# Small extra products of TensorE ahead of three waits for x, and a store issued from another queue

**Profile.** How to read it: one execution, slowest core, us unless ns; L and a number is a source line. 1 busy time by engine, 2 the same in 40 slices (tenths; PEclk the granted TensorE clock), 3 DMA queues, 4 the chain that set the end, 5 groups by cost and what they waited for, 6 DMA issues and landing times.

```text
span 241.5 us, 1834 instructions
## 1 busy us (share of the span) xinstructions
PE 188.4 (78%) x768; PEld 71.6 (30%) x768; DVE 102.0 (42%) x130; ACT 12.3 (5%) x17; POOL 0.2 (0%) x4
## 2 busy tenths in 40 slices
PE   0063636729389979599999999999999999989930
PEld 0010111202124322234343333333444433326610
DVE  1005505142250052210111133777788887786840
ACT  0000000000000002150033012000000000000000
POOL 0000000000000000000000000000000000000000
PEclk9999967575779999889999999999999999999996
DMA  7999999999999999999999999999999999999997
GB/s 272 434 434 434 434 434 434 432 434 434 410 459 434 391 429 417 447 427 442 402 426 434 426 432 427 432 423 427 428 432 418 429 432 425 419 433 425 436 419 320
DMA packets 7063, 101.89 MB, mean 422 GB/s; under 512 B 784, under 2 KB 912, under 8 KB 1680
## 3 DMA queue, kind: packets, MB, share of 16 engines
q1 hardware_dynamic: 5616, 92.80, 90.1%
q10 hardware_dynamic: 1440, 8.98, 8.9%
HBM read 85.00 MB, written 16.78 MB: 422 GB/s over the span
## 4 chain that ended last, share of the span: by engine, by line
PE 56%; DMA 38%; DVE 1%; issue 1%; SPq 1%
PE main_ps L231 24%; DMA x_sb<-wdd 23%; DMA x_sb<-x 15%; PE main_ps L219 15%; PE gen_ps L209 12%; PE gen_ps L198 5%; SPq L138 0%; DVE x_sb L323 0%; DVE wu L316 0%; SPq L147 0%
## 5 line engine op out<-in xcount | busy, mean ns | idle before, releaser
L288 DVE STREAM_TRANSPOSE turned<-gen_ps 128x512 f32<-128x512 f32 x32 | 22.9, 717 | 108.4 <-PE gen_ps L198 65.2
L198 PE MATMUL gen_ps<-x_sb,small_sb 128*32 128x512 f32 x224 | 38.2, 844 | 36.2 <-DMA x_sb<-wdd 36.2
L219 PE MATMUL main_ps<-x_sb,neck 128*128 128x512 f32 x128 | 59.0, 614 | 4.1 <-DMA x_sb<-x 4.1
L231 PE MATMUL main_ps<-neck,wu 128*128 128x512 f32 x128 | 58.9, 607 | 1.5 <-DVE wu L316 1.4
L323 DVE SCALAR_TENSOR_TENSOR x_sb<-main_ps,small_sb,x_sb 128x512 f32<-128x512 f32 x64 | 48.1, 751 | 11.1 <-PE main_ps L231 5.6
L231 PEld LDWEIGHTS main_ps<-neck,wu 128*128 128x128 f32 x128 | 30.0, 243 | 31.1 <-issue 19.9
L219 PEld LDWEIGHTS main_ps<-x_sb,neck 128*128 128x128 f32 x128 | 24.2, 195 | 39.3 <-issue 33.5
L209 PE MATMUL gen_ps<-ring,small_sb 128*32 128x512 f32 x256 | 30.8, 599 | 0.0
L198 PEld LDWEIGHTS gen_ps<-x_sb,small_sb 128*32 128x32 f32 x224 | 9.7, 148 | 63.5 <-issue 63.5
L295 DVE SCALAR_TENSOR_TENSOR neck<-turned,base 128x512 f32<-128x512 f32 x16 | 16.4, 1022 | 0.5
L316 DVE SCALAR_TENSOR_TENSOR wu<-turned,base 128x512 f32<-128x512 f32 x16 | 14.4, 898 | 0.1
## 6 DMA issues: line engine op xcount, KB each, us to landing
ring<-wdu SPq DMA_DIRECT2D x16, 2048.0 KB, 13.1
x_sb<-wdd SPq DMA_DIRECT2D x7, 4096.0 KB, 26.7
x_sb<-x SPq DMA_DIRECT2D x3, 3072.0 KB, 31.0
out<-x_sb SPq DMA_DIRECT2D x4, 1536.0 KB, 21.0
out<-x_sb ACTq DMA_DIRECT2D x3, 1536.0 KB, 12.5
ring<-wdd SPq DMA_DIRECT2D x2, 2048.0 KB, 30.9
x_sb<-x SPq DMA_DIRECT2D x2, 2048.0 KB, 36.2
x_sb<-x SPq DMA_DIRECT2D x2, 1536.0 KB, 30.7
```

Of the source, the lines that this page charges most:

```text
L198: last = nc.tensor.matmul(gen_ps[p % 2][QUAD * j:QUAD * j + QUAD, :], cond_t[h], wdd_cols(p, h, j), start=(h == 0), stop=(h == 1))
L219: last = nc.tensor.matmul(main_ps[b % MAIN_BANKS][:, :], neck[:, b, k * NECK:(k + 1) * NECK], x_col(k, b), start=(k == 0), stop=(k == DCH ...
L231: nc.tensor.matmul(main_ps[(BATCH + u) % MAIN_BANKS][:, :], wu_of(c, b), neck[:, b, :], start=True, stop=True).then_inc(up_done, 1)
L288: nc.vector.transpose(turned[p % 2][:, :], gen_ps[p % 2][:, :]).then_inc(gen_turned, 1)
```

**Starting point.**

| what | before |
|---|---|
| median time, us | 246.02 (245.67 to 246.37) |
| profiled execution, time, us | 242.91 |
| its span, us | 241.5 |
| mean granted TensorE clock | 0.927 |
| TensorE busy, us | 188.4 (78%) |
| VectorE busy, us | 102.0 (42%) |
| ScalarE busy, us | 12.3 (5%) |
| DMA, moved | 101.89 MB, mean 422 GB/s |

**Reference program.**

```python
def ref(x, h_lang, Wd, bd, Wu, bu, Wdd, bdd, Wdu, bdu):
    B, L, D = x.shape                       # 16, 512, 512
    dWd = ((h_lang @ Wdd.T + bdd) * 0.1).reshape(B, BN, D)   # BN = 128
    dWu = ((h_lang @ Wdu.T + bdu) * 0.1).reshape(B, D, BN)
    Wd_b = Wd + dWd
    Wu_b = Wu + dWu
    down = relu(einsum('bld,bnd->bln', x, Wd_b) + bd)
    up = einsum('bln,bdn->bld', down, Wu_b) + bu
    return x + up
```

**Change tried.** A helper multiplies finished columns of the last batch element's Wd with the condition vectors and writes into the generator's PSUM bank of an earlier step, once that step has been transposed. Nobody reads the results. It is called ahead of the wait for the first part of x with 6 products, and ahead of two later waits with 14 each. The second store of the first chunk moves from the queue of SyncE, where it came after all loads, to that of ScalarE, behind the first store.

```diff
@@ loads_and_stores
-            store(sp, 0, 1, 0, 6)
             store(sp, 0, 2, 0, 4)
@@ products
+            def keep_busy(p, n):
+
+                pe.wait_ge(gen_turned, p + 1)
+                for _ in range(n):
+                    nc.tensor.matmul(gen_ps[p % 2][0:QUAD, 0:2 * NECK], cond_t[0], neck[:, BATCH - 1, 0:2 * NECK],
+                                     start=True, stop=True)
+
@@
             pe.wait_ge(weights_ready, PAIRS // 2)
+            keep_busy(10, 6)
             pe.wait_ge(x_loaded[0][0], 16)
             down(0, 6, 0, 2)
             gen_wdd(12)
@@
             gen_wdd(15)
+            keep_busy(14, 14)
             pe.wait_ge(weights_ready, PAIRS)
             pe.wait_ge(x_loaded[0][3], 16)
             down(0, 6, 3, 1)
+            keep_busy(14, 14)
             pe.wait_ge(x_loaded[1][0], 16)
             down(6, 12, 0, 2)
@@ activations_and_stores
             store(act, 0, 0, 0, 6)
+            store(act, 0, 1, 0, 6)
             store(act, 2, 1, 0, 6)
```

**Effect.** The edit cost 2.2% of the run time.

| | before | after |
|---|---|---|
| median time, us | 243.36 (242.85 to 246.37, 10 runs) | 249.37 (248.79 to 249.99, 11 runs) |
| span of the profiled execution, us | 241.5 | 247.8 |
| mean granted TensorE clock | 0.927 | 0.938 |
| TensorE busy, us | 188.4 | 202.3 |
| DMA, moved | 101.89 MB, 422 GB/s | 101.89 MB, 411 GB/s |

The ratio of after to before, of the means of these runs (249.43 and 244.09 us), is 1.0219, with a 95% interval of 1.0178 to 1.0259: the kernel became slower by some 5 to 6 us, and the interval leaves open whether that is over 2%. The ratio of the medians would be 1.0247; half of the ten runs before lie between 243.65 and 246.37 us, which lifts their mean. More runs of the kernel before brought its median down from 246.02 to 243.36 us; the comparison uses these.

The account below looks back on a forecast made before the run. The prediction took TensorE to set the end, with DMA busy in nearly every slice: 8.6 us late, TensorE ends near 240.4, and a 4.5 us tail gives a 245.7 span, 4.2 longer. Forecast 250.2 us, range 246.8 to 253.5.

Parts of the forecast that it names:

- The price of a product: Extra products on TensorE all go to the same 32 rows: 0.45 us each, 2.7 for six, 6.4 for fourteen.
- The first six products: Ahead of the first part of x: end near 74.1, 2.4 us late; waits for wdd swallow 1.6.
- The delay behind the second of the two later waits: After both batches of fourteen, TensorE reaches 115.7 instead of 107.07, 8.6 us late, and nothing behind wins it back.
- The step that failed: TensorE sets the end: it waits for loads until 107.03 us, then runs without a gap to 231.78.
- a short tail of 4.5 us behind the last sum: At the kernel's end, the tail shrinks from 8.9 to 4.5 us, since the stores' backlog drains meanwhile.
- its branch of over 2%: Later generator frees the ring later, DMA runs dry some 3 us around 150, backlog remains: 253 us; chance 0.41.
- The time: Whole kernel: span 245.7 us, 4.2 longer, so 250.2 us timed, 1.7% up.
- its two main outcomes: Timed result of the whole kernel: within 2%, chance 0.55, or slower, chance 0.41.
- The earlier store: Store moved earlier fills DMA gaps, helping the tail behind the last sum shrink from 8.9 to 4.5 us.
- The clock: Six last-chunk products take 5.3 us instead of 7.08 at clock 0.83; this gain is lost in the delay.

**Why the prediction was right or wrong.**

The main cause of the loss: 28 extra products, which last 12.4 us ahead of two waits for x that had lasted 3.2 us together, let the generator begin with Wdu 7.0 us late (the six main products between them gave back 1.7 us, at a higher clock). The ring buffers came free as late, and the first store was issued as late. DMA, which had moved 422 GB/s on average from end to end, ran short of work. From 140 to 175 us it moved 353 GB/s instead of 428, which is 6.1 us of its time; the span grew by 6.3 us. With a delay of the same size put behind the last Wdu load, TensorE ended 6.9 us late and the kernel took 244.06 us against 242.98, which the interval doesn't tell from no change. With 7 products instead of 14 at both places, the main products behind the second of these waits began only 1.3 us late, DMA moved 427 GB/s in the same stretch, and the kernel took 242.90.

Point by point:

- The price of a product. The prediction took 0.45 us for each, four times the generator's rate per record at half the columns, since all go to the same 32 rows of a bank. Fourteen took 6.2 us, so 0.44. The Trainium skill, "TensorE: Matmul & The Clock Gate", section "Why this matters for your kernels", says that small-M products run concurrently when each output is put at its own 32 PSUM partitions; the trace agrees: 16 records of the generator, twice as wide, take 1.85 us over four groups, 28 of the new ones take 6.2 us in one.
- The first six products. The prediction had them delay the main products by 2.4 us, which a later wait would mostly swallow. In the changed kernel they delayed nothing (71.72 against 71.69), because the generator steps ahead of them were quicker (5.02 us instead of 6.34), at a higher clock (0.82 against 0.66 at 60 to 70 us). That isn't the products' work: with the store moved alone those steps took 5.00 us. In the run with seven at the later places the main products behind the six did begin 1.9 us late, and the waits for Wdd swallowed all but 0.2 us of it.
- The delay behind the second of the two later waits: 8.6 us predicted, 7.0 measured. The waits for Wdu at 185 and 191.7 us (1.6 us), which the prediction didn't have, brought the end to 240.54, where it had been put at 240.4. This agreement is luck, two errors that cancel. These waits come with the early store; with the products alone they are absent.
- The step that failed: "TensorE is about to become the engine that sets the end", and the sum by it, TensorE's end and a short tail of 4.5 us behind the last sum, in which the stores land. The tail measured 6.5 us. What sets the end is DMA: bytes that it couldn't move in the middle are moved last. With the delay put behind the last Wdu load, TensorE ended at 238.71 and the span was 242.4; with the products alone ahead of the waits it ended at 239.00 and the span was 249.4. The prediction did see that a later generator would free the ring late and that DMA would run dry near 150; it kept that for its branch of over 2%, with a chance of 0.41, and sized it at 3 us where it was 6.1.
- The time. That 250.2 us came within 0.9 of the measured 249.37 is luck as well: it started from 246.02 us, the median of two runs, where ten gave 243.36, and added 4.2 us to the span, where 6.3 came. It forecast 1.7% more; the measurement says 2.2%, with an interval of 1.8 to 2.6%, so that the data don't decide between its two main outcomes, within 2% and slower.
- The earlier store. The prediction said that it fills gaps of DMA. It does, but only a gap that the products opened: taking it back cost 1.5 us more by the medians (250.91 against 249.37), though the intervals of the two ratios overlap, and without the products it was worth nothing (242.98 against 242.98).
- The clock. The prediction was right that the gain in clock would be lost in the extra time. At 100 to 110 us the granted clock went from 0.83 to 1.00 and six main products from 7.08 to 5.42 us. Even with seven products, which keep this and hold TensorE back by only 1.3 us behind the second wait, there was no time to win, since DMA moved 427 GB/s there at 140 to 175 us, as before (428).

The Trainium skill, "Perfetto Trace Analysis", section "Identifying Performance Opportunities", says that a kernel can have several regimes whose most-contended engine changes. The traces agree for the changed kernel: from 140 to 175 us TensorE, busy throughout, set how fast buffers came free and when the first store could start, and DMA fell to 353 GB/s, between stretches of 429. In the kernel before, the chain of waits names TensorE from 107.07 us to the end of its work, but DMA moved 421 GB/s ahead of that and 424 to 428 behind it: a chain that goes over to another engine didn't mean that the limit had.

**What to carry to other kernels.**

Size filler work by the shortest wait that it must fit, in time on that engine: here seven products (3.2 us) in place of a wait of 2.7 us cost nothing, fourteen (6.2 us) did. Where an engine's steps release the buffers of a stream that is itself full, ask of each delay what loads it holds up: here 7 us cost about 6 us while loads were still to be issued, 1.3 us at the same place cost nothing, and 7 us after the last load about 1 us. In this kernel, moving a store earlier paid, if at all, only where DMA had a gap.

**What the runs showed of the hardware.**

A DMA share near 1 didn't mean that DMA moved all it could. In the changed kernel the share (the last figure but one) was 1.01 at 160 to 170 us with 365 GB/s, and also 1.01 at 180 to 190 with 433:

```profile
160.00:170.00 10.00, 10.00 (x47) 3.33 (x46) 7.98 (x12) 0.00 (x0) 0.00 (x0) 1.00 1.01 365
180.00:190.00 10.00, 9.40 (x39) 5.05 (x32) 7.35 (x11) 0.00 (x0) 0.00 (x0) 1.00 1.01 433
```

To find a starved stream, read GB/s.

A wait didn't always bring TensorE's clock down at the same place. Before, the low clock fell on the six products at 99.5 us (7.08 us) and the 24 records at 107.07 took 10.57; with the store alone, after nearly the same wait, the six took 5.39 us and the 24 records 12.26. The place of the drop thus moved by some 7 us between these two profiles; with the products in place no such stretch was seen in the three profiles that had them at these waits.
